# Multiplying a constant tile on TensorE while it waits, in a chain of sixteen phases on 8 cores

**Profile.** The page is one execution under the profiler, slowest core; times in us unless marked ns, Lnnn a source line. Parts: engine busy times, 40 slices in busy tenths (PEclk is TensorE's granted clock), DMA queues, the critical chain, the costliest instruction groups (busy, mean ns, idle before and its releaser), DMA issues. The chain is left out here.

```text
span 1814.5 us, 34723 instructions; the slowest of 8 cores (1803.3 to 1814.5 us)
## 1 busy us (share of the span) xinstructions
PE 1494.2 (82%) x12526; PEld 1115.8 (61%) x12526; DVE 1269.1 (70%) x3191; ACT 1003.7 (55%) x2447; POOL 479.1 (26%) x649
## 2 busy tenths in 40 slices
PE   4698885769999799699997986799999966876767
PEld 2366774347787699577876885444444434765657
DVE  3774997569998565599885665388888815853854
ACT  3312430658878554488885442247777743852663
POOL 1262852054453000454540002100000014402310
PEclk9798896889999899899998997869999987988898
DMA  4000100021000100210001002412222102011000
GB/s 106 24 24 18 33 5 1 1 61 35 21 13 6 34 19 1 61 30 25 13 6 29 25 24 82 149 49 72 61 62 71 40 1 82 4 52 61 20 8 15
DMA packets 42858, 65.38 MB, mean 36 GB/s; under 512 B 8426, under 2 KB 26496, under 8 KB 41024
## 3 DMA queue, kind: packets, MB, share of 16 engines
q1 hardware_dynamic: 41472, 62.04, 11.8%
q0 software_dynamic: 288, 0.79, 0.2%
q10 hardware_dynamic: 928, 0.34, 0.1%
HBM read 51.78 MB, written 8.52 MB: 33 GB/s over the span
## 5 line engine op out<-in xcount | busy, mean ns | idle before, releaser
L2243 DVE TENSOR_REDUCE ah_mpart<-ah_ps_m 128x1 f32<-128x1024 f32 x192 | 228.2, 1217 | 54.0 <-PE ah_ps_m L2283 53.9
L2204 ACT ACTIVATE ah_pm<-ah_ps_s 128x512 f32<-128x512 f32 x384 | 204.6, 597 | 60.4 <-PE ah_ps_s L2301 56.0
L1329 POOL TENSOR_TENSOR wa_turned<-wa_by_cos,wa_by_sin 128x1024 f32<-128x1024 f32 x43 | 102.2, 2377 | 281.7 <-DVE wa_by_sin L1444 281.7
L2283 PE MATMUL ah_ps_m<-ah_k_st,ah_q_st 48*128 48x512 f32 x384 | 154.6, 482 | 26.0 <-DVE ah_mpart L2243 14.8
L1380 ACT ACTIVATE wa_pr<-wa_pr,wa_nmx 128x256 f32<-128x256 f32 x336 | 167.0, 509 | 7.8 <-DVE wa_nmx L1492 6.2
L2301 PEld LDWEIGHTS ah_ps_s<-ah_q_st,ah_k_st 50*128 50x128 f32 x512 | 82.7, 191 | 95.4 <-ACT ah_pm L2204 77.0
L2301 PE MATMUL ah_ps_s<-ah_q_st,ah_k_st 50*128 50x512 f32 (+1 forms) x512 | 137.6, 380 | 3.3 <-DMA ah_q_st<-ah_m2T 1.1
L1321 POOL TENSOR_TENSOR wa_rn<-wa_ssm,consts 128x16 f32<-128x16 f32 x43 | 126.7, 2946 | 3.6
L1398 ACT ACTIVATE wa_pT<-wa_ps_p 128x512 f32<-128x512 f32 x168 | 92.2, 597 | 61.0 <-PE wa_ps_p L1600 61.0
L1486 DVE CUSTOM_DVE_ANT_0 wa_pr<-wa_ps_s,wa_mask 128x256 f32<-128x256 f32 x336 | 121.8, 419 | 4.1 <-PE wa_ps_s L1651 3.8
L1600 PE MATMUL wa_ps_p<-identity,wa_pr 128*128 128x128 f32 x672 | 102.8, 288 | 23.0 <-ACT wa_pr L1389 17.4
(11 more groups left out here) (294 smaller groups left out, 4427.1 us busy)
## 6 DMA issues: line engine op xcount, KB each, us to landing
lw_stage<-in_l_w_dram SPq DMA_DIRECT2D x36, 256.0 KB, 3.5
ah_k_st<-k_parts SPq DMA_DIRECT2D x32, 256.0 KB
lw_stage<-in_l_wqkv_dram SPq DMA_DIRECT2D x24, 256.0 KB, 3.1
wa_table_in<-in_l_table_all_dram SPq DMA_DIRECT2D x32, 128.0 KB
k_parts<-ai_parts SPq DMA_DIRECT2D x16, 256.0 KB
ah_k_st<-k_parts SPq DMA_DIRECT2D x32, 128.0 KB
ah_q_st<-q_parts SPq DMA_DIRECT2D x32, 96.0 KB
late<-inner SPq DMA_DIRECT2D x42, 63.5 KB
```

What stands on the lines that cost most here:

```text
L1329: nc.gpsimd.tensor_tensor(turned[:, :, :], by_cos[:, :, :], by_sin[:, :, :], ALU.add).then_inc(sum_done, 1)
L2204: nc.scalar.activation(pm[:, i % RING * COLS:(i % RING + 1) * COLS], ps_s[i % 3][:, :], ACT.Exp, scale=DF ** -0.5).then_inc(p_ready, 1)
L2243: nc.vector.reduce_max(mpart[:, u, i // 2, i % 2:i % 2 + 1], ps_m[i % 2][:, :, :].rearrange("p a k -> p (a k)"), AX_X).then_inc(max_done, 1)
L2283: mm = nc.tensor.matmul(ps_m[i // 2 % 2][:, i % 2, :], q_st[MAX_ROWS, u, t * P:(t + 1) * P].bitcast(F32R), k_st[MAX_ROWS, u, ch * COLS:(ch ...
```

**Old kernel.**

| | before |
|---|---|
| time, median of 3 runs | 1817.27 us (1814.59 to 1819.39) |
| profiled execution, slowest core | 1814.5 us |
| spans of the 8 cores | 1803.3 to 1814.5 us |
| mean granted TensorE clock, by core | 0.898 to 0.912 |
| TensorE busy | 1494.2 us (82%) |
| VectorE busy | 1269.1 us (70%) |
| ScalarE busy | 1003.7 us (55%) |
| GpSimd busy | 479.1 us (26%) |

**Computes.**

```
x = x + 0.5 * kan(layernorm(x))       # 64 inputs, a 16-wide ReLU net of each, then back to 256 channels
x = x + memory(layernorm(x))          # q, k, v, gate; y_t = q_t M_t, M_t = decay * M_(t-1) + (g k)_t v_t; out + layer norm
x = x + 0.5 * kan(layernorm(x))
x = x + 0.5 * local(layernorm(x))     # 2 layers: 8 heads, window of 128, softmax; then a gated MLP, 256 -> 2*682 -> 256
x = x + attention(layernorm(x))       # 16 heads of 16, full softmax over all 2048 tokens
x = x + 0.5 * local(layernorm(x))
```

**Patch.** A helper, `Warm`, holds a 128x128 tile of ones and issues products of it with itself, repeated to 512 columns, into a PSUM bank that nothing reads until a later product starts it anew. TensorE's programs call it at the start and end of the phases, and inside some of their first and last steps. Nothing waits for these products and they signal nothing; TensorE issues them in order with its other work. `memory_out` gets a bank of its own for them. The core of the diff (the other hunks only pass `warm` on):

```diff
+class Warm:
+    def __init__(self, nc, c):
+        self.nc = nc
+        self.ones = c.enter_context(nc.sbuf_tensor("warm_ones", [P, P], F32R))
+
+    def fill(self):
+        self.nc.gpsimd.memset(self.ones[:, :].bitcast(F32), 1.0)
+
+    def __call__(self, bank, count):
+        for _ in range(count):
+            self.nc.tensor.matmul(bank, self.ones[:, :], self.ones[:, None, :].to_broadcast([P, 4, P]), start=True, stop=True)
...
 def token_wise_kan
+        KEEP_AT, KEEP, END_WARM = 3, 16, 24
...
             def _(pe):
+                warm(ps_o[:, 0, :], begin_warm)
                 if arrived:
                     pe.wait_ge(arrived[NG], 16)
                 def turn(n, p):
                     wait_reuse(pe, zT_ready, n, 1, KD)
+                    if n == KEEP_AT:
+                        warm(ps_o[:, 0, :], KEEP)
                     pe.wait_ge(z_ready, n * G + G)
...
                 pipeline(NG, 2, [(1, sum_bias), (1, turn), (2, project), (3, begin), (4, outwards)])(pe)
+                warm(ps_t[:, 0, :], END_WARM)
...
 def decay_memory:
+                    warm(ps_q[:, 0, :], 12)
                     pe.wait_ge(loaded, 16 * w.LOADS)
...
                             pe.wait_ge(zT_low, n * KD + KD)
+                            if n == 0 and m == 0:
+                                warm(ps_q[:, 0, :], 12)
...
                     pipeline(NG, 2, order + [(3, gate_or_v(i)) for i in range(4)])(pe)
+                    warm(ps_t[:, 0, :], 8)
...
 def memory_scan:
+                warm(ps_u[:, :], 8)
                 pipeline(TILES, 2, [(1, turn_k), (1, scores), (1, sum_chunks), (2, outputs)])(pe)
...
 def memory_out:
+        ps_w = c.enter_context(nc.psum_tensor("mo_pw", [P, 512], F32))
...
                 pipeline(ng, 2, [(0, out)])(pe)
+                warm(ps_w[:, :], 44)
...
 def window_attention:
+    FILL_WARM, DRAIN_WARM = 8, 5
...
+                warm(ps_o[:, :], 4)
                 def turn_h(n, u):
...
                         if i == 2:
+                            if n < 3:
+                                warm(ps_p[0][:, :], FILL_WARM)
                             pe.wait_ge(hT_low, min(n + 2, nt) * 2)
...
                 def turn_p(*js):
                     def stage(n, u):
+                        if js[0] == 0 and n + L_ATT - L_PROJ >= nt:
+                            warm(ps_qk[0][:, :], DRAIN_WARM)
                         for j in js:
...
                     (L_LATE, times_wo), (L_QK, turn_qk), (L_ATT, weigh(0, 1))])(pe)
+                warm(ps_qk[0][:, :], 10)
...
 def gated_mlp:
+                warm(ps_o[:, 0, :], 6)
...
                 def hidden(first, last):
                     def stage(n, p):
+                        if n == 0 and first == 0:
+                            warm(ps_o[:, 0, :], 6)
                         pe.wait_ge(z_low, n * KD + KD)
...
                 pipeline(ng, 2, [(2, hidden(0, MT // 2)), (1, turn), (3, outwards), (2, hidden(MT // 2, MT))])(pe)
+                warm(ps_t[:, 0, :], 6)
...
 def attention_inputs:
+                warm(ps_v[:, 0, :], 16)
                 def turn(u, p):
+                    if u == 1:
+                        warm(ps_v[:, 0, :], 10)
                     wait_reuse(pe, zT_ready, u, 1, KD)
...
                     v_products(pair)
+                warm(ps_t[:, 0, :], 16)
...
 def attention_heads:
+                warm(ps_s[2][:, :], 24)
                 def for_max(i):
...
                         if i % 2 == 1:
                             mm.then_inc(m_done, 1)
+                        if n == 0 or (n == 1 and i < LATE):
+                            warm(ps_s[2][:, :], 1)
...
                 pipeline(NU, 2, order)(pe)
+                warm(ps_m[0][:, 0, :], 6)
...
 def attention_out:
                 pipeline((QT // 2), 2, [(1, project), (0, turn)])(pe)
+                warm(ps_t[:, 0, :], 20)
...
 def build:
+        warm = Warm(nc, c)
...
+                warm.fill()
```

More of the change, by code:

```diff
@@ L185, in load, with token_wise_kan @@
             eng.dma_start(to, src).then_inc(loaded, 16)
-def token_wise_kan(nc, x, ident, kan, consts, arrived=None, loaded=None, inner=None, prefetch=None):
+def token_wise_kan(nc, x, ident, kan, consts, warm, begin_warm, arrived=None, loaded=None, inner=None, prefetch=None):
     NF, HID, ON_PE = kan.NF, kan.HID, kan.ON_PE
@@ L436, with decay_memory @@
 DECAY_MIN = 1e-8
-def decay_memory(nc, x, ident, consts, w, loaded, W):
+def decay_memory(nc, x, ident, consts, warm, w, loaded, W):
     DH = 16
@@ L700, in _ @@
                     pipeline(NG, 2, order + [(3, gate_or_v(i)) for i in range(4)])(pe)
+                    warm(ps_t[:, 0, :], 8)
             S.close()
         W.place_attention()
-        memory_scan(nc, W, q_r, k_g, v_tok, (tk, tq, powers[:, :, SL // 2:SL // 2 + CL], powers[:, :, CL:CL + 1]),
+        memory_scan(nc, W, warm, q_r, k_g, v_tok, (tk, tq, powers[:, :, SL // 2:SL // 2 + CL], powers[:, :, CL:CL + 1]),
                     (a_sb, vb, kb, v_eo), w, k_g)
-        memory_out(nc, x, consts, k_g, z, w)
+        memory_out(nc, x, consts, warm, k_g, z, w)
 def turn_group(nc, ps_t, z, ident, p, g=G):
@@ L714, in turn_group, with memory_scan @@
     return last
-def memory_scan(nc, W, q_r, k_g, v_tok, tables, zeroed, w, y):
+def memory_scan(nc, W, warm, q_r, k_g, v_tok, tables, zeroed, w, y):
     tk, tq, th, last_decay = tables
@@ L913, in outputs, with memory_out @@
                         last.then_inc(y_done, 1)
+                warm(ps_u[:, :], 8)
                 pipeline(TILES, 2, [(1, turn_k), (1, scores), (1, sum_chunks), (2, outputs)])(pe)
         S.close()
-def memory_out(nc, x, consts, y, z, w):
+def memory_out(nc, x, consts, warm, y, z, w):
     g, BANKS = 2, 4
@@ L1017, in __init__, with local_transformer @@
         self.of_tile = [n for n, many in enumerate(size) for _ in range(many)]
-def local_transformer(nc, x, inner, ident, consts, w, W, masks, nt, skip, sizes, store, stored, again):
+def local_transformer(nc, x, inner, ident, consts, warm, w, W, masks, nt, skip, sizes, store, stored, again):
     groups = Groups(sizes)
@@ L1036, in local_transformer @@
                 norm = LateNorm(nc, sb, S, inner, late, shifted, consts, skip, groups)
-                window_attention(nc, inner, ident, consts, w, W, layer, masks[layer], first, nt - first, skip - first,
+                window_attention(nc, inner, ident, consts, warm, w, W, layer, masks[layer], first, nt - first, skip - first,
                                  late, shifted, groups, norm)
-                gated_mlp(nc, inner, ident, consts, w, W, layer, 1 if layer == 0 else 0 if again else None, skip, groups,
+                gated_mlp(nc, inner, ident, consts, warm, w, W, layer, 1 if layer == 0 else 0 if again else None, skip, groups,
                           late, norm, (x, store, stored, not again) if layer == 1 else None)
@@ L1190, in mlp, with window_attention @@
             (self.w2[0], self.w2[1], self.w["w2"][layer].rearrange("p m d -> p (m d)"))], steps)
-def window_attention(nc, inner, ident, consts, w, W, layer, masks, first, nt, skip, late, shifted, groups, norm):
+def window_attention(nc, inner, ident, consts, warm, w, W, layer, masks, first, nt, skip, late, shifted, groups, norm):
     L_TURN, L_PROJ, L_QK, L_ATT, L_LATE = 0, 1, 2, 3, 4
@@ L1652, in add_products, with gated_mlp @@
     return last
-def gated_mlp(nc, inner, ident, consts, w, W, layer, following, first, groups, late, norm, finish):
+def gated_mlp(nc, inner, ident, consts, warm, w, W, layer, following, first, groups, late, norm, finish):
     ng, g = len(groups.size), max(groups.size)
@@ L1891, in __init__, with attention_inputs @@
         self.bo = c.enter_context(nc.sbuf_tensor("full_bo", [P, D], F32))
-def attention_inputs(nc, x, x_own, ident, consts, w, q_parts, k_parts, v_all, x_dram, x_stored, own, full, wo_in):
+def attention_inputs(nc, x, x_own, ident, consts, warm, w, q_parts, k_parts, v_all, x_dram, x_stored, own, full, wo_in):
     rows_own, rows_dram = own
@@ L2083, in early_pair, with attention_heads @@
     return stage
-def attention_heads(nc, ident, q_parts, k_parts, v_all, o_all):
+def attention_heads(nc, ident, warm, q_parts, k_parts, v_all, o_all):
     COLS = 512
@@ L2342, in _, with attention_out @@
                 pipeline(NU, 2, order)(pe)
+                warm(ps_m[0][:, 0, :], 6)
         S.close()
-def attention_out(nc, x, inner, ident, consts, full, wo_in, o_all, keep_first):
+def attention_out(nc, x, inner, ident, consts, warm, full, wo_in, o_all, keep_first):
     with ExitStack() as c:
@@ L2486, in _ @@
                 nc.gpsimd.memset(consts[:, 2, :], -1.0)
-        token_wise_kan(nc, x, ident, kan, consts, arrived, kan_loaded,
+                warm.fill()
+        token_wise_kan(nc, x, ident, kan, consts, warm, 48, arrived, kan_loaded,
                        prefetch=lambda sp: memory.load(sp, memory_loaded))
@@ L2491, in build @@
         W = LocalWeights(nc, c, of("l_"))
```

(14 more changed lines are left out.)

**Effect.** New time over old: 1.0133, so slower.

The kernel became slower. The changed kernel takes 1844.49 us (median of 4 runs, 1842.43 to 1855.68), the kernel before in the same runs 1818.33 us (1814.59 to 1825.92); the ratio is 1.0133, with a 95% interval from 1.0094 to 1.0171. The predicted range ended at 1811 us. In some executions of a kernel the cores of one die show a lower granted clock and the time is up to 5% longer; ratios and their intervals leave these executions out, the medians and ranges given with them do not.

A forecast was written before the change was run, and what follows sets the result against it. The prediction held that no engine bounds the whole span, with losses where phases fill or drain. From 1817 us it took 37 us won back by a higher clock and added 8 us at borders: 1788 us, range 1762 to 1811.

The forecast's parts named there:

- The change acts where a phase fills or drains, and the clock will be kept up: At phase fills and drains, products after TensorE's waits run at clock 0.5; fillers were to keep the clock up.
- A filler takes about 0.24 us, some 615 take 145 us of TensorE, and most of it hides in waits: All fillers: 512 columns cost 0.24 us each, 145 us in all, up to twice that at half clock, mostly hidden.
- In the heads 18 us at the lower clock become about 12, a gain of 6 us: In the attention heads, a kept-up clock shortens 18 us at clock 0.5 to about 12, gaining 6 us.
- Of the 94 us in reach (TensorE's busy time times the missing share of its clock) the fillers win back 0.4, or 37 us: Whole kernel: of some 110 us, 94 lie outside the memory scan; a share of 0.4 gives about 37 us.
- Fillers at the ends of phases hold the barrier, 8 us in all: At some 16 phase borders, fillers outlast other engines or overrun waits, costing 0.5 us each, 8 us in all.
- The strongest way to the other side: the clock still falls, fillers overrun by 25 us in all, 1832 us: In waits the clock falls; fillers at 0.48 us overrun by 25 us, win back 10: 1832 us; slower had chance 0.11.
- A chance of 0.11 for slower: Whole kernel: chance 0.11 for slower, against 0.80 for faster by over 0.3% and 0.09 for within 0.3%.

**Why the prediction was wrong.**

**The main cause.** The change put one constant product on all 128 rows behind each of the first 33 products for the maxima in `attention_heads`, which use 48 rows. The two didn't overlap. At the start of the heads they took turns at 0.72 us each, VectorE got its pair of products every 2.89 us and not every 1.27 us, and the stretch up to the first product with the values grew from 28.2 to 53.4 us. With these 33 alone added to the kernel before, it took 1844.5 us; with all of the change but these 33, 1814.5 us; the kernel before took 1819.3 us beside them, and the change itself 1844.5 us. With the 33 cut to 48 rows that the products leave free, the stretch took 28.2 us: filler and product then started together. Fillers of the products' height on the products' own rows were not run; by an estimate from the spacing of products of one height at the lower clock (0.43 us) they would cost 7 us of the 25, and the change of height the other 18. On this the Trainium skill's "TensorEngine Tiling (Array Packing)", Key Properties, says that a change of the array's tiling mode drains TensorE. By that rule each turn between the two heights pays; the traces agree: 0.72 us between starts at the lower clock and 0.43 us at full clock with mixed heights, 0.43 us at the lower clock for 48-row products in a row and 0.23 us at full clock for full-height fillers in a row. The traces show the longer spacing, not the drain itself.

**Step by step.**

- "The change acts where a phase fills or drains, and the clock will be kept up": right in direction. The mean granted clock rose from 0.906 to 0.942, and to 0.954 without the 33. At the start of the heads it wasn't kept up.
- "A filler takes about 0.24 us, some 615 take 145 us of TensorE, and most of it hides in waits": the price is right for fillers in a row at full clock (24 in 5.72 us). That TensorE was busier by just 145 us is luck: without the 33 it was busier by 103 us, and the 33 with the turns that they forced brought the rest. This is the step that failed, and it failed in the heads. The prediction priced a filler by its columns alone, at a cost of 0.5 us for each border, and had no term for fillers between products that feed another engine. This term measured 25 us. The kernel before had the price on record in its first kan, where at a clock of 0.50 a full-height product starts 0.73 us after one of 512 columns on 64 rows (core 1):

```profile
65.26 0.79 PE L397 MATMUL ff_kan_po<-kan_out_bias,kan_ones 64*128 64x512 f32 x1
65.99 2.07 PE L399 MATMUL ff_kan_po<-kan_wout,ff_kan_g 128*128 128x256 f32 x4
```

- "In the heads 18 us at the lower clock become about 12, a gain of 6 us": wrong. The clock didn't rise there: from the first product of the heads on it was at 0.50 for 34 us in the kernel before and for 34 us with all fillers but the 33 (58 us with them), as the mean of the cores. So nothing came back. With the 33 taken out, the first stretch took 28.0 us against 28.2 us before, the rest of the heads 273.9 against 274.3. In the first stretch a higher clock had little to give: VectorE's reductions paced it, one every 1.27 us of which VectorE worked 1.18 us. What it would give behind that stretch, no run shows.
- "Of the 94 us in reach (TensorE's busy time times the missing share of its clock) the fillers win back 0.4, or 37 us": mis-sized. Without the 33, the phases that became shorter (the second kan, both local transformers) gave back 3.9 + 8.2 + 5.0 = 17 us, a share of 0.18. That product of busy time and missing clock, taken over the kernel's own products alone, in fine steps and with the scan, fell from 117 to 67 us (mean of the cores). So the fillers brought back some 50 us of TensorE's time, and a third of it showed in the kernel's. That the rest ran beside chains of VectorE, ScalarE and transfers fits the waits, but wasn't tested.
- "Fillers at the ends of phases hold the barrier, 8 us in all": near in size, in part by luck, and wrong in where. Up to the scan's end the first phases alone grew by 1.1 + 3.1 + 1.6 + 2.9 = 8.7 us (the change without the 33); what borders cost behind them is hidden in the net gains there. The clearest piece is one border. After the last product of the first kan, the 24 fillers took 6.89 us, and VectorE, which had stood idle for 1.30 us at this border, stood idle for 6.87 us. VectorE's timeline of the kernel before, then of the change without the 33 (both core 1):

```profile
70.09 1.41 DVE L134 BATCH_NORM_STATS2 mem_mem_ln_parts<-x_tiles 128x6 f32<-128x256 f32 x4 [1.30 <-PEq L109]
```

```profile
77.00 1.41 DVE L149 BATCH_NORM_STATS2 mem_mem_ln_parts<-x_tiles 128x6 f32<-128x256 f32 x4 [6.87 <-PEq L124]
```

The scan's 2.9 us were not taken apart: its length varied by 1.8 us with no filler near it, in the run that had only the 33.

- "The strongest way to the other side: the clock still falls, fillers overrun by 25 us in all, 1832 us": the size was near and the clock did fall, but the overrun wasn't spread over the waits. It lay in one place, and covering the wait didn't cure it: with 44 fillers ahead, the first products ran at full clock, the clock fell 3.1 to 6.3 us later, and the kernel took 1837.7 us. Even a kept clock would have left some 7 of the 25 us, by an estimate: at full clock two products and two fillers took 1.71 us against the reduction's 1.27 us, 16.5 times. A chance of 0.11 for slower was too low, since 33 fillers had been put between products whose consumer was 93% busy.

So the balance of the whole change, from the first products of the phases as the mean of the 8 cores: 25.2 us lost in the heads, 10.0 us lost up to the end of the memory scan, 13.1 us won in the second kan and the two local transformers, and 2.7 us lost in small pieces, which makes the 24.8 us by which the mean core grew.

**What to carry to other kernels.**

Work that only keeps TensorE's clock up belongs in waits, never between products that feed an engine near its limit; if it must stand there, give it the same tile height as the products and rows that they leave free, so that both run at once (starts 0.72 us apart became starts within 0.01 us). Before counting a lower clock as a loss, ask which engine paces that stretch: here VectorE was at work for 1.18 of every 1.27 us at a clock of 0.50, and faster products had little to give. Fillers ahead of a barrier have to end before the slowest other engine does: 24 of them lengthened VectorE's idle time at one border by 5.6 us.

**What the runs showed of the hardware that was not expected.**

A TensorE that the trace records as fully busy doesn't imply the higher clock. In the changed kernel it was busy 10.00 us of 10 for four stretches in a row from 1180 to 1220 us, at 0.50 (1.2 GHz) throughout, and it came back to 1.00 (2.4 GHz) only when the scores and the products with the values had joined the maxima; in the kernel before it came back some 29 us earlier (mean of the cores), at the same point of the work. The Trainium skill's "TensorE: Matmul & The Clock Gate", Why this matters for your kernels, advises to keep TensorE continuously busy to reach the higher clock. Here the measurement decides: busy by the record was not enough while products of mixed height took turns, or while 48-row products came in pairs (busy 9.09 us of 10 at 0.50 without the 33, on core 0; columns as in the first table of stretches):

```profile
1180.00:1190.00 10.00, 9.09 (x16) 3.98 (x16) 9.29 (x9) 0.00 (x0) 0.00 (x0) 0.50 0.04 17
1190.00:1200.00 10.00, 8.06 (x14) 3.27 (x13) 9.24 (x11) 1.50 (x2) 0.00 (x0) 0.50 0.24 64
```

A clock between the two levels showed as well. Cores 0 and 1 of the changed kernel ran steadily at 0.81 from about 400 to 450 us in the first window attention, where cores 2 to 7 had 1.00; in the kernel before, cores 4 and 5 had 0.81 from 400 to 440 us. The same page of the Trainium skill, Part 1 on the clock gate, tells of a peak-current limit that takes a die to 13/16 of the clock (0.81) when three of its cores run dense matmuls. The level agrees; the extent doesn't, as here it touched two cores of a die and not four.
